# A graph-and-attention tower: a 128-column look-up by kind in place of the nodes' norm and turns, last distances beside codes and search, count matches beside the naming

**Profile.** How to read it: one execution, slowest core, us unless ns; L and a number is a source line. 1 busy time by engine, 2 the same in 40 slices (tenths; PEclk the granted TensorE clock), 3 DMA queues, 4 the chain that set the end, 5 groups by cost and what they waited for, 6 DMA issues and landing times. The chain is left out here.

```text
span 3016.2 us, 63744 instructions
## 1 busy us (share of the span) xinstructions
PE 2308.2 (77%) x25783; PEld 1815.3 (60%) x25783; DVE 2285.8 (76%) x4571; ACT 1307.2 (43%) x1845; POOL 438.0 (15%) x464
## 2 busy tenths in 40 slices
PE   2788897478771947578889898999938949897578
PEld 1455586467661622477889898989937634332446
DVE  3788899889868457347999999999972863565478
ACT  0444396367661003265455555556613421334233
POOL 0000000000015400072101010100026400100046
PEclk9999999699885868589899999999967875898589
DMA  2999900000003000133233223232320000000000
GB/s 77 261 290 302 274 15 1 1 1 1 1 8 111 15 0 0 21 100 126 70 106 109 99 95 114 91 118 105 118 105 9 1 1 0 0 0 0 0 9 28
DMA packets 78590, 209.87 MB, mean 70 GB/s; under 512 B 22598, under 2 KB 40390, under 8 KB 74696
## 3 DMA queue, kind: packets, MB, share of 16 engines
q1 hardware_dynamic: 70024, 180.27, 18.9%
q10 hardware_dynamic: 2304, 25.17, 2.0%
q0 software_dynamic: 6144, 3.03, 0.6%
HBM read 170.24 MB, written 38.14 MB: 69 GB/s over the span
## 5 line engine op out<-in xcount | busy, mean ns | idle before, releaser
L1661 PE MATMUL s_row_ps<-s_table,s_hot 128*128 128x96 bf16 x18432 | 821.4, 209 | 96.2 <-DVE s_hot L1746 67.5
L1661 PEld LDWEIGHTS s_row_ps<-s_table,s_hot 128*128 128x128 bf16 x18432 | 816.8, 100 | 100.6 <-issue 71.9
L270 PE MATMUL s_dist_ps<-s_gap,s_pick 128*128 128x256 f32 x2048 | 492.1, 392 | 15.3 <-ACT s_gap L286 15.3
L286 ACT ACTIVATE s_gap<-s_query,s_negkey 128x256 f32<-128x256 f32 x1024 | 428.7, 504 | 117.3 <-PE s_dist_ps L270 112.7
L270 PEld LDWEIGHTS s_dist_ps<-s_gap,s_pick 128*128 128x128 f32 x2048 | 384.1, 193 | 121.1 <-ACT s_gap L286 43.7
L1758 DVE COPY_PREDICATED s_got<-s_masks,s_row_ps 128x128 f32<-128x128 uint8 x1536 | 317.1, 302 | 69.8 <-PE s_row_ps L1661 68.5
L1716 ACT ACTIVATE s_hot<-s_square,ones 128x2048 bf16<-128x2048 bf16 x128 | 255.9, 1999 | 180.8 <-PE s_row_ps L1661 180.7
L1710 ACT ACTIVATE s_square<-s_code,s_minus_name 128x2048 bf16<-128x2048 f16 x128 | 256.0, 2000 | 111.7 <-DMA s_code<-code_row 97.2
L1697 POOL TENSOR_TENSOR s_product<-s_got,s_att 128x1024 f32<-128x1024 f32 x32 | 83.3, 2605 | 759.2 <-DVE s_hot L1746 718.5
L1746 DVE TENSOR_SCALAR s_hot<-s_code,s_code_name 128x2048 bf16<-128x2048 f16 x256 | 181.7, 758 | 4.3 <-DMA s_code<-code_row 4.2
L679 DVE SCALAR_TENSOR_TENSOR s_kept<-s_hi,s_half_p,s_row_ps 128x1024 f16<-128x1024 uint8 x128 | 163.1, 1275 | 0.0
(11 more groups left out here) (451 smaller groups left out, 3341.7 us busy)
## 6 DMA issues: line engine op xcount, KB each, us to landing
s_lo<-lo_row SPq DMA_DIRECT2D x128, 512.0 KB, 5.8
s_code<-code_row SPq DMA_DIRECT2D x128, 512.0 KB
slot_rows<-s_rows ACTq DMA_DIRECT2D x16, 1536.0 KB, 5.3
s_hi<-hi_row SPq DMA_DIRECT2D x256, 64.0 KB, 4.3
s_words_i<-in_tokens SPq DMA_DIRECT2D x1, 4096.0 KB, 12.0
start_rows<-s_got SPq DMA_DIRECT2D x4, 1024.0 KB, 7.7
s_dst_rows<-start_rows SPq DMA_DIRECT2D x1, 4096.0 KB, 12.7
s_x_t<-x_rows SPq DMA_DIRECT2D x1, 4096.0 KB, 13.9
```

The costliest lines, as they stand in the source:

```text
L270: nc.tensor.matmul(self.dist_ps[row % 2][:, :], self.pick[:, HALF - 1 - u:3 * HALF - 1 - u], self.gap[:, n % self.AHEAD], start=False, sto ...
L286: self.nc.scalar.activation(self.gap[:, n % self.AHEAD], self.query[:, row // 4], ACT.Relu, bias=self.negkey[:, n:n + 1]).then_inc(self.ga ...
L1661: last = nc.tensor.matmul(row_ps[half][:, k, 0:SLOTS * GF], hot[:, half, m, k * P:(k + 1) * P], table[:, s, m].rearrange("p k f -> p (k f) ...
```

**Timings so far.**

| what | us |
|---|---|
| median of 3 runs (lowest to highest) | 3020.54 (3019.31 to 3024.85) |
| the profiled execution: its time / its span | 3017.95 / 3016.2 |
| busy in the span: TensorE / VectorE / ScalarE / GpSimd | 2308.2 / 2285.8 / 1307.2 / 438.0 |
| 1,024 distance products, TensorE L270, busy | 492.1 |
| 1,024 distance activations, ScalarE L286, busy | 428.7 |

**Task.**

```python
h = _L0_tok_ref(x, ...)                     # 8 x 1024 x 64, depends on the word alone
h = h + _L0_attn_ref(_layernorm(h), ..., L0_attn_a2a)
#   a2a: the 255 positions of a sentence that take part ("chosen"); L1 distances of q and k of these
h = h + _L0_ffn_ref(_layernorm(h), L0_ffn_W_gat, L0_ffn_att_src, L0_ffn_att_dst, ..., L0_ffn_edge_index)
#   hg = (x_flat @ W_gat).reshape(M, 4, 4)
#   a_src, a_dst = (hg * att_src).sum(-1), (hg * att_dst).sum(-1)
#   e = leaky_relu(a_src[src] + a_dst[dst]); softmax over the edges of each dst; weighted sum of hg[src]
#   scores -> top 2 of 4 experts -> out = sum of gate * (gelu(x @ W1 + b1) @ W2 + b2)
```

**Modification.**

`look_up` now multiplies the one-hot columns by a table of 128 columns, `both`, which holds for each kind the normed row and the plain row side by side; `kind_table` writes it as it goes. The result `both_t` stands as node columns, 64 normed over 64 plain. Behind the loop, 64 products with `out_w` (the `gat_w` columns over the upper half, a unit matrix over the lower) give each node's projection and its `h` row in one step, read by ScalarE and VectorE in turn; the head scores are computed in the same stage, and the normed half is stored while that goes on. The calls of `to_nodes`, `norm_project` and `head_scores` at this place go. Of the 1,024 distance units the last 32 leave the sort's stage: 12 stand in `lay_codes` and 20 in `find_segments`, on TensorE and ScalarE. The 32 count matches leave `word_values` and stand in the naming, one after each fourth group.

```diff
     UNITS = BLOCKS * PAIRS * HALF
     AHEAD = 8
+    LAY, LAID, FIND, FOUND = UNITS - 32, UNITS - 26, UNITS - 20, UNITS - 10
...
+        self.count = sb("word_count", [P, self.BLOCKS, BATCH])
...
-                pe.wait_ge(counted, 1)
...
-                    for s in range(BATCH):
-                        done.wait(dve)
-                        done.add(v.scalar_tensor_tensor(
-                            match[:, :], words[:, s * SEQ:(s + 1) * SEQ], t.block_word[:, b:b + 1], chosen[:, :],
-                            ALU.is_equal, ALU.mult, accum_out=count[:, b, s:s + 1]))
-                done.wait(dve)
-                dve.sem_inc(counted, 1)
...
+                def count(n):
+                    b, s = divmod(n, BATCH)
+                    if n >= 2:
+                        dve.wait_ge(matched, n - 1)
+                    v.scalar_tensor_tensor(match[:, n % 2], words[:, s * SEQ:(s + 1) * SEQ], wt.block_word[:, b:b + 1], chosen_words[:, :],
+                                           ALU.is_equal, ALU.mult, accum_out=wt.count[:, b, s:s + 1]).then_inc(matched, 1)
+
                 compare(0)
                 for g in range(COL_GROUPS):
                     if g + 1 < COL_GROUPS:
                         compare(g + 1)
                     keep(g)
+                    if g % 4 == 3:
+                        count(g // 4)
...
-        shares[-1] = wt.UNITS
+        shares[-1] = wt.LAY
...
-                wt.read_row(act, wt.UNITS // wt.HALF - 1)
...
+def find_segments(nc, c, sorted_keys, bounds, start_rows, x_rows, not_first, minus_low, has_none, wt):
...
+                wt.sum_gaps(pe, wt.FIND, wt.FOUND)
                 pe.wait_ge(below_ready, 1)
                 for t in range(TILES):
                     for k in range(2):
...
                     last = nc.tensor.matmul(which_ps[:, t:t + 1], below[:, t], ones_b[:, :], start=True, stop=True)
                 last.then_inc(matched, 1)
                 nc.tensor.matmul(total_ps[:, :], c.ones[:, :], valid[:, :], start=True, stop=True).then_inc(matched, 1)
+                wt.sum_gaps(pe, wt.FOUND, wt.UNITS)
+
+            @block.scalar
+            def _(act):
+                wt.make_gaps(act, wt.FIND, wt.UNITS)
+                wt.read_row(act, wt.UNITS // wt.HALF - 1)
...
+def look_up(nc, c, w, words, chosen, both, h, proj, own_score, heads, x_rows):
 
     HALF = SEQ // 2
...
+        both_t = sb("both_t", [P, TILES, P])
+        out_w = sb("out_w", [P, GF + D])
+        att = sb("att", [P, 2, GF])
+        own, tmp = sb("own", [P, TILES, GH]), sb("tmp", [P, 2, TILES, GF])
+        node_ps = [ctx.ps(f"node_ps{j}", [P, HALF]) for j in range(2)]
+        out_ps = [ctx.ps(f"out_ps{j}", [P, T4, GF + D]) for j in range(4)]
...
+            @block.sync
+            def _(sp):
+                sp.wait_ge(weights_ready, 1)
+                sp.dma_start(out_w[0:D, 0:GF], w["gat_w"]).then_inc(loaded, 16)
+                load_all(sp, [(att[:, 0], on_every_partition(w["att_src"], GF)), (att[:, 1], on_every_partition(w["att_dst"], GF))], att_in)
+                sp.wait_ge(copied, 2 * BATCH)
+                sp.dma_start(x_rows[0:D], both_t[0:D]).then_inc(spilled, 16)
+                sp.wait_ge(spilled, 16)
...
+                done.add(v.memset(out_w[:, :], 0.0))
...
+                v.tensor_copy(out_w[D:P, GF:GF + D], c.ident[D:P, D:P]).then_inc(weights_ready, 1)
...
+                for n in range(1, TILES // T4, 2):
+                    dve.wait_ge(given, n + 1)
+                    v.tensor_copy(proj[:, n * T4:(n + 1) * T4], out_ps[n % 4][:, :, 0:GF]).then_inc(read_v, 1)
+                    v.tensor_copy(h[:, n * T4:(n + 1) * T4], out_ps[n % 4][:, :, GF:GF + D]).then_inc(read_v, 1)
+                dve.wait_ge(att_in, 32)
+                dve.wait_ge(read_v, TILES // T4)
+                dve.wait_ge(read_s, TILES // T4)
+                for k in range(2):
+                    done.add(v.tensor_tensor(tmp[:, k], proj[:, :, :], att[:, k].unsqueeze(1).to_broadcast([P, TILES, GF]), ALU.mult))
+                done.wait(dve)
+                v.tensor_reduce(own[:, :, :], tmp[:, 0].rearrange("p t (h e) -> p t h e", h=GH), AX.X, ALU.add).then_inc(ready, 1)
+                v.tensor_reduce(heads[:, :, :], tmp[:, 1].rearrange("p t (h e) -> p t h e", h=GH), AX.X, ALU.add).then_inc(ready, 1)
+                dve.wait_ge(ready, 2)
+                done.add(v.tensor_tensor(own_score[:, :, :], own[:, :, :], heads[:, :, :], ALU.add))
+                done.wait(dve)
+                v.scalar_tensor_tensor(own_score[:, :, :], own_score[:, :, :], 0.2, own_score[:, :, :], ALU.mult, ALU.max)
...
-                        for j in range(2):
-                            nc.tensor.matmul(node_ps[half][:, :], chosen_table[:, j, s], hot[:, half, 0, j], start=(j == 0), stop=False)
-                        for j in range(2):
-                            last = nc.tensor.matmul(node_ps[half][:, :], plain_table[:, j], hot[:, half, 1, j], start=False, stop=(j == 1))
+                        for kind, first in ((0, 2 + 2 * s), (1, 0)):
+                            for j in range(2):
+                                last = nc.tensor.matmul(node_ps[half][:, :], both[:, first + j].rearrange("p a d -> p (a d)"), hot[:, half, kind, j],
+                                                        start=(kind == 0 and j == 0), stop=(kind == 1 and j == 1))
                         last.then_inc(hot_used, 1)
+                pe.wait_ge(loaded, 16)
+                pe.wait_ge(weights_ready, 1)
+                pe.wait_ge(copied, 2 * BATCH)
+                for n in range(TILES // T4):
+                    if n >= 4:
+                        pe.wait_ge((read_s, read_v)[n % 2], n - 2 - n % 2)
+                    for k in range(T4):
+                        last = nc.tensor.matmul(out_ps[n % 4][:, k], both_t[:, n * T4 + k], out_w[:, :], start=True, stop=True)
+                    last.then_inc(given, 1)
...
-                        nc.scalar.copy(node_t[:, s * SEQ + half * HALF:s * SEQ + (half + 1) * HALF], node_ps[half][:, :]).then_inc(copied, 1)
+                        first = (2 * s + half) * PER
+                        nc.scalar.copy(both_t[:, :, first:first + PER].rearrange("d t p -> d p t"),
+                                       node_ps[half][:, :].rearrange("d (p t) -> d p t", t=TILES)).then_inc(copied, 1)
+                for n in range(0, TILES // T4, 2):
+                    act.wait_ge(given, n + 1)
+                    nc.scalar.copy(proj[:, n * T4:(n + 1) * T4], out_ps[n % 4][:, :, 0:GF]).then_inc(read_s, 1)
+                    nc.scalar.copy(h[:, n * T4:(n + 1) * T4], out_ps[n % 4][:, :, GF:GF + D]).then_inc(read_s, 1)
...
-def head_scores(nc, c, w, proj, own_score, heads, x_t, x_rows):
...
+def kind_table(nc, c, w, chosen_table, plain_table, table, both):
...
+        x, feats, square = both[:, :, 0], both[:, :, 1], sb("square", [P, N, D])
...
+                wt.sum_gaps(pe, wt.LAY, wt.LAID)
...
+                wt.sum_gaps(pe, wt.LAID, wt.FIND)
...
+                wt.make_gaps(act, wt.LAY, wt.LAID)
...
+                wt.make_gaps(act, wt.LAID, wt.FIND)
...
-                kind_table(nc, c, w, chosen_table, plain_table, table)
-                with Stage(nc, c) as u:
-                    node_t = u.sb("node_t", [D, NODES])
-                    look_up(nc, c, words, chosen, chosen_table, plain_table, node_t)
-                    to_nodes(nc, c, node_t[:, :], h, False)
-            with Stage(nc, c) as t:
-                x_t = t.sb("x_t", [D, TILES, P])
-                norm_project(nc, c, h, x_t, w["gat_w"], proj)
-                head_scores(nc, c, w, proj, own_score, heads[:, :, :], x_t[:, :, :], x_rows[0:D])
+                both = t.sb("both", [P, KINDS_HI, 2, D])
+                kind_table(nc, c, w, chosen_table, plain_table, table, both)
+                look_up(nc, c, w, words, chosen, both, h, proj, own_score, heads, x_rows)
             aggregate(nc, c, w, code_row, masks, table, not_first, minus_low, has_none, heads, start_i, start_rows, slot_rows, last_rows)
```

More of the change, by code:

```diff
@@ L382, in word_values @@
         e = sb("e", [P, 2, BLOCKS, PAIRS, VOCAB])
-        count, match = sb("count", [P, BLOCKS, BATCH]), sb("match", [P, SEQ])
+        count = t.count
         weighed = sb("weighed", [P, BLOCKS, PAIRS, BATCH, D])
@@ L392, in word_values @@
         turn_ps = [ps(f"turn_ps{j}", [D, 4, P]) for j in range(2)]
-        cleared, e_ready, counted, weighed_ready, den_done, num_done, num_read, gate_in, gate_out, turn_in, turned, turn_out, step = map(
-            sem, ("cleared", "e_ready", "counted", "weighed_ready", "den_done", "num_done", "num_read", "gate_in", "gate_out", "turn_in",
+        cleared, e_ready, weighed_ready, den_done, num_done, num_read, gate_in, gate_out, turn_in, turned, turn_out, step = map(
+            sem, ("cleared", "e_ready", "weighed_ready", "den_done", "num_done", "num_read", "gate_in", "gate_out", "turn_in",
                   "turned", "turn_out", "step"))
```

(80 more changed lines are left out.)

**After the run.** The edit saved 3.2% of the run time.

The changed kernel takes 2922.88 us (median of 4 runs, 2920.46 to 2934.25) against 3021.26 us before (4 runs): a ratio of 0.968, 95% interval 0.9654 to 0.9707. The two profiled executions have spans of 3016.2 and 2921.2 us, so 95.0 us are to be found in the traces. First the page of the changed kernel: busy times, and the 40 slices, now of 73 us each.

The account below looks back on a forecast made before the run. The prediction took the stages to run one after another behind barriers, so each one's own length counts. Its terms, 82 + 13 - 6 - 10 = 79 us saved, gave 2942 us, with a range of 2924 to 2964.

Parts of the forecast that it names:

- The look-up: Look-up with turns, nodes' norm and head scores: 176 us become 90 to 103 us, store hidden beneath; 82 us saved.
- 128 weight columns: Loop of the look-up: 128 weight columns instead of 64 should cost nothing; about 69 us until the first turned rows stays.
- the warm case: Behind the look-up's loop: the 64 products run warm and take 15 us.
- the cold one: Behind the look-up's loop: the 64 products stay cold and take 27 us, 12 us more in the slow-side sum.
- The distances: Sort's end, where VectorE waits 24.1 us: half the remaining units leave into idle time of two stages; 13 us saved.
- The counts' move: In `word_values`: the counts' 42.7 us leave, but the stage waits again for GpSimd's gather, so nothing is gained there.
- a cold restart of TensorE: In `word_values`: TensorE stalls nearly 30 us for the gather and may restart at half clock; 6 us lost.
- 10 us lost in the naming: Naming: 32 matches need about VectorE's 42.2 us of transfer waits; buffers absorb most but not all, 10 us lost.

**Why the prediction was right in its mechanisms and too small in its sum.**

The change made the kernel 98 us faster (3021.26 to 2922.88 us); 79 us had been forecast, and the range down to 2924 us ended 1 us above the measured median. **The main cause is the new look-up: from its first instruction to that of the edge aggregation 176.0 us became 89.4 us, and put alone on the old kernel it brought that start forward by 86.3 us.** Here 64 products of 14.5 us in all give projections and node rows at once; before it, the turns, the norm of all 8,192 nodes, and the turn-and-project loop had taken 95 us, and the scores with their exposed store 14, of which 6 are left. Which of these stretches gave how much was read from the traces; they were not taken away one by one.

Point by point:

- *The look-up, forecast 82 us saved, measured 86.5.* That 128 weight columns cost no more than 64 held: 54 us of loop contain the same 120 instructions and 52.4 us of TensorE in both traces. The products were given 15 us at full clock and 27 at half; they ran at full clock in 14.5, 1.2 us behind the look-up's loop, which had it at 1.00. That the price held is in part luck: it was read from products with 8 moving columns, and these have 80; the weight loads filled 14.37 of the 14.49 us, so the columns did not show. The 82 lay between the warm case, 86, and the cold one, 73, and the warm one came.
- *The distances, forecast 13 us, measured 13.1 in the sort and nothing lost where they went.* VectorE's wait at the end of the sort fell from 24.07 to 9.76 us.
- *The counts' move brings `word_values`, the stage of the word attention's 16 heads, nothing, since VectorE waits there for GpSimd's gather next.* This held. The 42.7 us of matches left it, and the wait for GpSimd's 64 gathers, 1.35 us before, became 34.78. A kernel in which VectorE turned to the gathered blocks only behind the last head took 2899.75 us, and its stage 131.5 us instead of 155.0. With that in place the counts' move is worth 34.2 us of the stage (165.7 against 131.5 us). Without it the stage takes 155.0 us with the counts moved and 154.7 with them in it.
- *A mis-sized term: 6 us lost there to a cold restart of TensorE.* The forecast gave no working for the 6. TensorE did stall, 32.4 us, and did restart at half clock, but the stage grew by only 0.7 us. The restart is with 512-column products, and the load of their weights goes from 0.34 to 0.19 us after 3.5 us:

```profile
1017.88 0.50 PEld L437 LDWEIGHTS s_num_ps<-s_weighed,s_e 128*128 128x128 f32 x2 [33.21 <-DVE s_gap L477]
...
1020.60 0.34 PEld L437 LDWEIGHTS s_num_ps<-s_weighed,s_e 128*128 128x128 f32 x1 [0.52 <-issue]
1021.34 0.19 PEld L437 LDWEIGHTS s_num_ps<-s_weighed,s_e 128*128 128x128 f32 x1 [0.41 <-issue]
```

  VectorE's own steps, which with the gathered blocks in them take 3.5 us a head, stood beside that time. And the 512-column products had begun at half clock in the kernel before as well, behind 27.45 us of 8-column ones at 0.50, and there too the load fell to 0.19 us after 3.3 us (1001.56 to 1004.86).
- *A mis-sized term: 10 us lost in the naming to the matches.* The naming grew by 4.9 us. With the matches in it, it took 298.5 and 296.6 us in two traces (the changed kernel, and the one where VectorE turns to the gathered blocks late), without them 293.7, 293.7, 297.7, 295.0, 295.5 and 294.1 in the other six: a mean of 2.6 us more for what had been 42.7 us of VectorE's work, from ranges that overlap. VectorE's waits for transfers (at 261 to 302 GB/s in those slices) fell from 42.2 to 16.3 us; that the buffers let the transfers run on under the matches fits this, but no run varied the buffers.

The terms add to 86.5 + 13.1 - 0.7 - 4.9 = 94.0 us, and the two spans differ by 95.0. The errors of size lay on the same side, 4.5 us in the look-up, 5.3 in the restart and 5.1 in the naming. The other 3.4 us up to the 98.4 us of the medians is the spread of the runs: the profiled execution of before was one of its faster ones (3017.95 us).

As to why the look-up's part gained so much, two readings stood against each other: less work and fewer hand-overs, or a warm clock. The old turn-and-project loop ran at half clock for its 57 us. Unused products put into the old kernel raised the clock there, to 0.89 with one in each step, and with three in each round to full in the loop's first part only, and neither kernel was faster than the old one (3028.25 and 3025.41 us). From their steps, the unused products taken off, the loop at full clock is estimated at 39 to 42 us, and the clock's share in it at 15 to 18 of the 86 us. By this estimate the larger share is work and waiting taken away; no run shows it as a whole.

**What to carry to other kernels.**

Where a value depends only on a kind, everything behind the table that is linear in the row or common to the kind can move ahead of the spreading: two forms side by side in the weight columns cost the spreading product nothing here (52.4 us of TensorE either way), and a following product with a unit matrix in it turns and projects in one go. Before work is moved off a wait, look for the next wait of the same stage and where it is anchored: 42.7 us of count matches left `word_values`, and 34.8 us of waiting stood at its next anchor, because GpSimd's chain of gathers begins 7 us into the stage and takes 84 us whatever VectorE does. And where an engine waits for transfers in small pieces all through a stage, it may have room for nearly as much work as the waits add up to: here 42 us of them took the matches for some 3 to 5 us.

**What the runs showed of the hardware that was not expected.**

- The granted clock of TensorE was 0.50 through 27.45 us of unbroken 8-column products and rose to 1.00 some 3.5 us after 512-column products began again from a stall of 32 us. It also stood at 0.50 in a loop of turns, 16-column products and three unused 512-column ones a round, through a stretch in which TensorE was busy for all of its 15 us; with five such products a round it was 0.89 over stretches with 11.8 us busy of 15. The Trainium skill (TensorE: Matmul & The Clock Gate, Part 1: The HAM clock gate) has the clock set by how busy TensorE has been recently; here one stretch busy throughout stood at 0.50 and one busy for 11.8 of 15 us at 0.89, so the busy share that a profile shows does not tell it.
- In the column attention, code that none of these kernels changed, the clock came back at two different times. From the first to the last masking of scores it took 179 to 180 us in five of the eight traces and 187.4 to 187.5 us in three, those of the kernels that have the new look-up and the count matches in `word_values`. Two stretches of 10 us each, first of the changed kernel, whose first masking is at 2483.2 us, then of the same with the counts back, whose first masking is at 2482.4 us; columns as in the tables by stretch above, the third from the right is the clock:

```profile
2483.20:2493.20 10.00, 7.44 (x12) 2.10 (x10) 5.36 (x14) 2.33 (x6) 0.86 (x3) 0.54 0.00 0
2493.20:2503.20 10.00, 10.00 (x27) 3.71 (x26) 6.84 (x21) 3.75 (x8) 1.15 (x5) 1.00 0.00 1
```

```profile
2492.30:2502.30 10.00, 10.00 (x16) 3.27 (x15) 4.79 (x15) 2.01 (x5) 0.86 (x3) 0.50 0.00 1
2502.30:2512.30 10.00, 10.00 (x18) 3.58 (x19) 3.81 (x10) 1.87 (x5) 0.57 (x2) 0.67 0.00 1
```

  The clock was full some 10 us after the first masking in the one and some 26 us after it in the other, and the stage is 8 us longer. Why it rose late in these three is open; each kernel has one trace, so it is not shown either that the edit decides it. Differences of under 10 us in the whole time say little here about the edit that was made, and have to be read in the edited stages.
